# Four graph layers in one kernel: the merged last-and-first-layer stage with its blocks in pairs

## The diff under test

On TensorE the order of a merged stripe was: block 0, K product (second half of the stripe before last), block 1, piece, block 2, piece, block 3, K product (first half of the last stripe). It becomes: blocks 0 and 1, both pieces, blocks 2 and 3, both K products of the last stripe. The stage of the first graph, which has no pieces, runs all four blocks and then the two K products. On ScalarE the order was: blocks 1 and 2, sum of block 0, block 3, block 0 of the next stripe, sum of block 2. It becomes: blocks 0 and 1, sum of block 0, blocks 2 and 3, sum of block 2. VectorE, GpSimd and the loads keep their order.

```diff
 def layers_3_and_0(b):        # TensorE, merged stage
...
                     for q in range(Q):
                         if i > 0 or q > 1:
                             unit(b, i, q)
-                        if q == 0 and i > 1:
-                            k_pair(n - 2, s, 1, first=(i == 2))
-                        elif q in (1, 2) and i + 2 < T:
-                            at_product(i + 2, q - 1)
-                        elif q == Q - 1 and i > 0:
-                            k_pair(n - 1, 1 - s, 0, first=(i == 1))
+                        for k in range(KP):
+                            if q == 1 and i + 2 < T:
+                                at_product(i + 2, k)
+                            elif q == Q - 1 and i > 0:
+                                k_pair(n - 1, 1 - s, k, first=(i == 1))
...
+            def layer_0(b):   # TensorE, first graph
+                for k in range(2 * Q):
+                    unit(b, k // Q, k % Q)
+                for k in range(KP):
+                    k_pair(b * T, 0, k, first=True)
+                with pe.Fori(1, TP) as jj:
+                    for s in range(2):
+                        for q in range(Q):
                             unit(b, jj * 2 + s, q)
...
+                        for k in range(KP):
+                            k_pair(b * T + jj * 2 + s - 1, 1 - s, k)
 
             def layers_0_to_2(b, with_y=False):
                 n = b * T
-                k_pair(n + T - 2, 0, 1)
...
-            def pair_of_stripes(b, jj, last, with_y=False):    # ScalarE
+            def pair_of_stripes(b, jj, with_y=False):
 
                 for s in range(2):
                     i = jj * 2 + s
+                    head(b, i, 0)
                     head(b, i, 1)
-                    head(b, i, 2)
+                    k_sum(b * T + i, s, 0)
                     if with_y:
                         evacuate(b - 1, 3, s)
-                    k_sum(b * T + i, s, 0)
+                    head(b, i, 2)
                     head(b, i, 3)
-                    if not (last and s == 1):
-                        head(b, i + 1, 0)
                     k_sum(b * T + i, s, 2)
```

More of the change, by code:

```diff
@@ L633, in layers_3_and_0 @@
                         add_x(i - 1)
[L635 to L642, removed]
-                            unit(b, jj * 2 + s, q)
[L644 to L654, removed]
+            def layer_0(b):
[6 more added lines that the diff above has]
+                        for q in range(Q):
+                            unit(b, jj * 2 + s, q)
+                        for k in range(KP):
+                            k_pair(b * T + jj * 2 + s - 1, 1 - s, k)
             def layers_0_to_2(b, with_y=False):
                 n = b * T
-                k_pair(n + T - 2, 0, 1)
                 if with_y:
@@ L901, in layers_0_to_2 @@
                 if with_stats:
-                    head(b, 0, 0)
                     with act.Fori(0, TP - 1) as jj:
-                        pair_of_stripes(b, jj, False)
+                        pair_of_stripes(b, jj)
                 else:
                     with act.Fori(2, TP - 1) as jj:
-                        pair_of_stripes(b, jj, False)
-                pair_of_stripes(b, TP - 1, True, with_y=with_stats)
+                        pair_of_stripes(b, jj)
+                pair_of_stripes(b, TP - 1, with_y=with_stats)
                 nc.scalar.activation(warm[:, :], ones[:, 0:1], ACT.Sqrt)
@@ L970, in _ @@
             nc.scalar.activation(ident16[:, :], ident[:, :], ACT.Copy).then_inc(const_made, 1)
-            head(0, 0, 0)
-            pair_of_stripes(0, 0, True)
+            pair_of_stripes(0, 0)
             act.wait_ge(u_step, W0_STEP)
@@ L975, in _ @@
                 act.dma_start(w0s[(h + 1) * C - 1:(h + 1) * C, :], b0.rearrange("(a h) -> a h", a=1)).then_inc(b0_in, 16)
-            head(0, 2, 0)
-            pair_of_stripes(0, 1, False)
+            pair_of_stripes(0, 1)
             layers_0_to_2(0)
```

## The computation

```python
def L0(x, W, U, w_scale):
    Ws = 0.5 * (W + jnp.swapaxes(W, -1, -2))
    K = Ws * jax.nn.sigmoid(U @ U.T)[None, :, :]
    d = jax.lax.rsqrt(jnp.maximum(K.sum(axis=-1), EPS))
    K = K * d[:, :, None] * d[:, None, :]
    return w_scale * jnp.einsum('bnm,bmc->bnc', K, x)
def L1(h, adj, W0, W1, W2, Wout, ...):    # three times relu(adj @ (h @ W + b)), then h @ Wout + bout
def L2(x, adj, weight, bias):             # adj^T @ (x @ weight) + bias
def L3(x, adj, mask, weight, ...):        # (adj @ x + x) @ weight + bias, row norm, batch norm, relu
for L in (L0, L1, L2, L3):
    x = layernorm(x + L(x, adj, ...))
```

## Baseline

| what | before |
|---|---|
| median of 3 runs | 2397.58 us (2389.02 to 2400.06) |
| the profiled execution | 2397.07 us, its span 2395.3 us |
| TensorE matmul busy | 2213.9 us (92%) |
| VectorE busy | 1263.8 us (53%) |
| ScalarE busy | 986.3 us (41%) |
| GpSimd busy | 591.8 us (25%) |
| mean DMA rate | 180 GB/s |
| the merged stage, 660 to 670 us | of 10 us: PE 10.00, DVE 9.37, ACT 8.15, POOL 5.36; DMA 334 GB/s |

### One profiled run, no edit

The page is one execution under the profiler, slowest core; times in us unless marked ns, Lnnn a source line. Parts: engine busy times, 40 slices in busy tenths (PEclk is TensorE's granted clock), DMA queues, the critical chain, the costliest instruction groups (busy, mean ns, idle before and its releaser), DMA issues.

```text
span 2395.3 us, 42402 instructions
## 1 busy us (share of the span) xinstructions
PE 2213.9 (92%) x13122; PEld 1037.9 (43%) x13122; DVE 1263.8 (53%) x2597; ACT 986.3 (41%) x2089; POOL 591.8 (25%) x588
## 2 busy tenths in 40 slices
PE   4889999998999989999899989999899998999986
PEld 2344444443445434454444534444344543445354
DVE  7951189323982159721795119832398115962147
ACT  5831078202761047510683117711376104741036
POOL 2420044201441024300342004420144102430014
PEclk9999999999999999999999999999999999999998
DMA  8930689017960389415891179802795038931531
GB/s 231 315 109 18 245 273 288 30 67 272 297 225 27 115 285 304 140 44 197 271 303 56 44 266 295 266 27 73 275 302 193 30 137 279 309 115 44 211 141 71
DMA packets 337741, 430.59 MB, mean 180 GB/s; under 512 B 17234, under 2 KB 280404, under 8 KB 323156
## 3 DMA queue, kind: packets, MB, share of 16 engines
q1 hardware_dynamic: 335056, 419.79, 52.9%
q10 hardware_dynamic: 2564, 8.92, 1.2%
HBM read 416.58 MB, written 12.06 MB: 179 GB/s over the span
## 4 chain that ended last, share of the span: by engine, by line
PE 75%; DVE 8%; DMA 7%; issue 5%; ACT 3%; POOL 1%; ACTq 0%; SPq 0%; POOLq 0%; DVEq 0%
PE acc L548 13%; PE side L440 10%; PE acc L503 9%; PE acc L504 9%; PE acc L505 9%; PE acc L451 8%; PE acc L566 6%; DMA col_ring<-adj 4%; PE side L443 3%; DMA ht<-adj 3%; PE side L493 2%; DVE at L1025 1%; PE side L473 1%; PE side L458 1%; ACT gate L801 1%
## 5 line engine op out<-in xcount | busy, mean ns | idle before, releaser
L1415 POOL TENSOR_TENSOR pair<-pair,gate 128x512 f32<-128x512 f32 x256 | 325.9, 1273 | 627.0 <-DVE pair L1024 599.1
L440 PE MATMUL side<-ident,col_ring 128*128 128x128 f32 x2048 | 341.0, 290 | 101.5 <-DVE at L1025 38.3
L548 PE MATMUL acc<-at,xs 128*64 128x512 f16 x3072 | 390.5, 394 | 27.2 <-DVE xs L1133 24.2
L440 PEld LDWEIGHTS side<-ident,col_ring 128*128 128x128 f32 x2048 | 219.5, 143 | 394.7 <-issue 216.8
L798 ACT ACTIVATE at<-side 128x512 f32 (+1 forms) x512 | 305.9, 597 | 202.4 <-PE side L440 173.4
L503 PE MATMUL acc<-at,pair 128*128 128x512 f16 (+1 forms) x1024 | 388.4, 379 | 0.0
L504 PE MATMUL acc<-at,pair 128*128 128x512 f16 (+1 forms) x1024 | 388.1, 379 | 0.0
L505 PE MATMUL acc<-at,pair 128*128 128x512 f16 (+1 forms) x1024 | 388.1, 379 | 0.0
L1025 DVE TENSOR_TENSOR at<-side,at 128x512 f32 (+1 forms) x512 | 350.0, 684 | 0.0
L801 ACT ACTIVATE gate<-side 128x512 f32<-128x512 f32 x512 | 305.0, 596 | 0.1
L451 PE MATMUL acc<-pair,v 128*64 128x512 f32 x1024 | 273.3, 618 | 6.0 <-POOL v L1428 6.0
(11 more groups left out here) (172 smaller groups left out, 2162.9 us busy)
## 6 DMA issues: line engine op xcount, KB each, us to landing
col_ring<-adj SPq DMA_DIRECT2D x512, 256.0 KB, 5.0
row_ring<-adj SPq DMA_DIRECT2D x128, 512.0 KB, 5.6
ht<-adj SPq DMA_DIRECT2D x128, 512.0 KB, 5.6
pair<-adj SPq DMA_DIRECT2D x40, 1024.0 KB, 7.3
row_ring<-adj SPq DMA_DIRECT2D x32, 1024.0 KB, 5.2
col_ring<-adj SPq DMA_DIRECT2D x24, 1024.0 KB, 6.7
ht<-adj SPq DMA_DIRECT2D x16, 1024.0 KB, 6.0
xs<-adj SPq DMA_DIRECT2D x16, 512.0 KB, 5.0
```

What stands on the lines that cost most here:

```text
L440: mm = nc.tensor.transpose(turn[:, q % 2, t * P:(t + 1) * P], col_ring[:, q, t, :], ident[:, :])
L548: mm = nc.tensor.matmul(acc[g * C:(g + 1) * C, home, :], xs[:, i, part_ * C:(part_ + 1) * C], at[:, h, i, c:c + W], start=(first and n == ...
L1415: nc.gpsimd.tensor_tensor(k, k, gate[:, 0, :], ALU.mult).then_inc(k_done[q], 1)
```

## On the chip

The edit cost 2.4% of the run time.

The changed kernel took 2453.63 us (median of 4, 2445.21 to 2455.21) against 2395.71 us for the kernel before beside it. The ratio is 1.0237, with a 95% interval of 1.0211 to 1.0264: some 57 us slower. The profiled execution had a span of 2450.3 us against 2395.3 us.

The account below looks back on a forecast made before the run. TensorE bounded the merged stage at 6.76 us a stripe; a new ScalarE loop would swallow its saving and make 6.82 us, adding 128 x 0.06 = 8 us. It predicted 2405 us, with a range of 2380 to 2435.

Parts of the forecast that it names:

- TensorE set the pace before: Merged stage before the change: the chain holds only TensorE's work, 6.76 us a stripe; other engines have little room.
- TensorE's own work gets shorter: TensorE, merged stage: fewer changes between kinds of product save 0.16 to 0.2 us, so a stripe needs about 6.6 us.
- ScalarE's sum between the pairs sets the stripe, 6.82 us: ScalarE's sum waits for GpSimd's product: a loop of 3.40 us per half stripe, 6.8 a stripe, taken as 6.82.
- Some 16 stripes in each of 8 graphs: Where the loss recurs: 0.06 us more for each stripe, 128 x 0.06 = 8 us over the kernel.

## Afterwards

### Why the prediction was wrong

**The outcome and its cause.** The forecast was 2405 us, with a range to 2435; the kernel took 2453.6 us, 2.4% more than before. The main cause is that both K products stand behind block 3. With this alone put into the kernel before, it took 2447.2 us, 2.3% more. With ScalarE's new order alone it took 2410.7 us (0.8% more), and with the two last-layer pieces in a pair alone 2420.8 us (1.3% more). The three do not add up to the whole: a stripe goes by the longest of several rounds, and shortening another round brings nothing. A stripe of the merged stage took 6.76 us before, 6.81 with ScalarE's order alone, 6.91 with the pieces alone, 7.20 with the K products alone and 7.06 with the whole change, which is shorter than 7.20 because ScalarE's new order takes a sum off the round.

**TensorE set the pace before: right for the merged stages, not for graph 0.** In the merged stages the chain held only TensorE's work, 6.76 us a stripe. In graph 0, which has no pieces, a stripe's work on TensorE is 4 x 0.80 + 2 x 1.01 = 5.22 us, and yet a stripe took 6.50 us. The chain before shows why:

```profile
75.45 0.60 PE side L440 x4
...
77.45 0.70 DVE at L1025
...
78.28 0.63 PE side L440 x4
```

The transposes at 78.28 wait for VectorE's subtract, which gives their PSUM slot back. So the kind of wait that makes the loss stood in the trace of before already.

**TensorE's own work gets shorter: right, and undersized.** The forecast took 1.94 us for two K products in a row against 2 x 1.01, and supposed a like gain for the pieces, 0.16 to 0.2 us in all. But 1.94 is the length of a row of the timeline and 1.01 a step of the chain. In chains alone, two K products take 1.87 us instead of 2.02 and two pieces 1.42 instead of 1.54: 0.27 us a stripe. The blocks gain as well (0.71 us from block 0 to block 1, where 0.80 was counted). It brought nothing, as TensorE turned from busy to waiting.

**ScalarE's sum between the pairs sets the stripe, 6.82 us: this is the step that failed.** The forecast had one new loop: ScalarE's copy, VectorE's add, GpSimd's product, ScalarE's sum, twice a stripe. The loop exists and its size was nearly right. With ScalarE's new order alone it sets the pace in graph 0, at 6.73 us a stripe against the forecast 6.8, and a merged stripe takes 6.81 us, the kernel 0.8% more. In the changed kernel GpSimd's two products of a stripe start 3.36 us apart (664.68 and 668.04), against the forecast 3.40. But the sum's waits (171.5 us on the page) lie in idle time of ScalarE, because another round is longer: 7.06 us. The prediction found one new loop and took it for the only one.

**What it left out: the round through the two transpose slots.** TensorE works through its operations in the order of the program, as the timelines here show, and a block's slot comes back only with VectorE's subtract. In the merged stage the old order put other work behind each block, so each slot had time to come back. With the blocks in pairs, the path runs from block 0 over ScalarE's copy and VectorE's adds and subtracts of two blocks to block 3 (4.42 us), then block 3 and both K products (2.64 us): 7.06 us. Nearly every number was in the trace of before: copy to add 0.63, about 0.6 for each operation of VectorE in a row, 0.80 for a block, 1.94 for two K products. The prediction had added up TensorE's own work, not the waits on the way. The Trainium skill says in "Perfetto Trace Analysis", section "Optimization Strategy", that the same gap repeating on the engine that should be saturated can mean there isn't enough SBUF or PSUM for the next tile. The trace agrees: a 0.67 us gap before block 3 in stripe after stripe, ended by the operation that frees its PSUM slot. In this kernel work between the blocks, which it had before, keeps that gap away; no run tried another slot.

**Pairing the pieces costs too.** The prediction saw only a gain there. Put alone into the kernel before it costs 1.3% and a stripe takes 6.91 us: block 2 stands behind both pieces, its copy comes late (ScalarE idles 1.13 us for it), and block 0 of the next stripe waits for block 2's slot. With the whole change but the K products apart, a stripe takes 6.91 us as well and the kernel 2428.7 us.

**Some 16 stripes in each of 8 graphs: right as to the place.** The loss is in the merged stages, 6.6 us longer in the mean of the seven, and in graph 0's first layer, 7.8 us; the rest of a graph grew by 0.2 us in the mean of the eight. But the 0.30 us for each stripe in the middle of a stage make only 2.9 of the 6.6 us. The rest lies at the stage's ends, where the waits differ from those in the middle. The granted clock was lower too (0.96 in the first merged stage, 0.99 before). How much of the rest is waits and how much is the clock is not told apart; the clock's share of the whole loss is under an estimated 20 us, by the granted clock of the two executions (0.986 and 0.978).

**Not settled.** ScalarE's new order alone costs 0.8%, or some 20 us by its ratio of 1.0084 (1.0052 to 1.0116), while a stripe in the middle of the merged stage grew by only 0.05 us. Between the two profiled executions it was 14.6 us: 8.5 in the seven merged stages, 1.2 in graph 0, and 4.8 in the rest of the graphs, which the edit does not touch. Most of the 8.5 us lies behind a stage's last stripe: in four of the seven stages the last pair of K products met the lower clock. In the first of them it took 3.58 us (at 419.82) instead of 1.94, with a granted clock of 0.79 from 416 to 424 us, where the kernel before had 1.00 from 413 to 421 us. Why the clock fell there, and where the 4.8 us come from, is open. An order of TensorE that keeps the gain in its own work without a long round was not found: the two pairings were tried one at a time, and each made the kernel slower. VectorE leaves little to win in any case: it was busy 36.21 of 40 us in the merged stage (640 to 680 us), by which an estimate of its own work is 6.4 us a stripe.

### What to carry to other kernels

When work of an in-order engine is regrouped, add up every round that passes through it, not its own work alone: from the operation that fills a buffer, over all who must read it, to the operation that needs it back, plus whatever stands in the queue ahead of the next fill. With two slots and two readers in a row, filler work is worth most between the fills; behind a pair it is on the round in full, here 1.87 us for the two K products. A trace of before can show such a round in a stage where the engine has less to do, as graph 0 did here. Test the parts of a reordering one at a time: here the three cost 2.3%, 1.3% and 0.8% alone and 2.4% together, and one of them (ScalarE's order) made another cheaper: with TensorE's whole new order and ScalarE's old one a stripe took 7.21 us, with both new 7.06.

### What was not expected of the hardware

A change of the kind of product on TensorE costs time that pairing saves: 1.01 us for one K product and 1.87 for two in a row, 0.77 for one piece and 1.42 for two, so 0.15 and 0.12 us for each pair. The saving was measured inside kernels that became slower. That it is the change of kind that costs is inferred from these numbers; no run took it apart.

The granted clock stayed at 1.00 from 640 to 680 us in the merged stage of the changed kernel, though TensorE idled 0.67 us ahead of one block in each stripe. So the 0.30 us a stripe there are not the clock's. In graph 0, with idle times of 1.31 and 0.72 us in each stripe, it fell at times to the lower of its two levels (1.2 and 2.4 GHz): 0.93 granted from 30 to 130 us, where it was 1.00 before. The four kernels with the K products in a pair were granted 0.93 to 0.95 there, the four others 1.00.
